# Query projection in a bank of the scores and last of the three, and the maxima of four heads subtracted by VectorE in place of TensorE

**Profiler page.** The page is one execution under the profiler, slowest core; times in us unless marked ns, Lnnn a source line. Parts: engine busy times, 40 slices in busy tenths (PEclk is TensorE's granted clock), DMA queues, the critical chain, the costliest instruction groups (busy, mean ns, idle before and its releaser), DMA issues.

```text
span 668.5 us, 20740 instructions
## 1 busy us (share of the span) xinstructions
PE 630.0 (94%) x6044; PEld 548.4 (82%) x6044; DVE 508.6 (76%) x1845; ACT 463.5 (69%) x1235; POOL 443.2 (66%) x572
## 2 busy tenths in 40 slices
PE   3999999999999999999999979999999999999991
PEld 1777877777878788778777768999999999999991
DVE  5577778889887788888788766777766666678876
ACT  2566677777777777777777766766455555588887
POOL 6444334467777777777777777777777777566663
PEclk9999999999999999999999998999999999999997
DMA  4121561172352322222112412345333223356787
GB/s 112 21 56 28 152 175 23 26 189 49 43 117 38 76 51 51 68 43 46 38 38 47 98 56 65 92 110 124 89 93 90 81 89 91 90 180 176 201 270 226
DMA packets 104505, 61.96 MB, mean 93 GB/s; under 512 B 57698, under 2 KB 93924, under 8 KB 104420
## 3 DMA queue, kind: packets, MB, share of 16 engines
q1 hardware_dynamic: 95200, 42.96, 27.7%
q0 software_dynamic: 8768, 17.86, 8.0%
q10 hardware_dynamic: 452, 0.15, 0.1%
HBM read 30.33 MB, written 24.07 MB: 81 GB/s over the span
## 4 chain that ended last, share of the span: by engine, by line
PE 80%; DVE 9%; issue 5%; ACT 3%; DVEq 1%; POOL 0%; ACTq 0%; POOLq 0%
PE pair_ps L1588 16%; PE pair_ps L1435 8%; PE av_ps L1452 7%; PE s_ps L1425 5%; PE s_ps L1402 5%; PE s_ps L1572 4%; PE s_ps L1574 4%; PE s_ps L1573 4%; PE misc_ps L1517 4%; PE av_ps L1449 4%; PE pair_ps L1495 3%; PE misc_ps L1478 3%; PE misc_ps L1519 2%; PE misc_ps L1555 2%; PE misc_ps L1472 2%
## 5 line engine op out<-in xcount | busy, mean ns | idle before, releaser
L707 POOL DMA_INDIRECT expert_out<-late,row_now x142 | 148.5, 1046 | 57.6 <-issue 37.7
L863 ACT ACTIVATE late<-s_ps,late 128x256 f32<-128x256 f32 x284 | 111.2, 475 | 59.4 <-PE s_ps L1574 58.0
L685 POOL DMA_INDIRECT routed<-soon x128 | 129.5, 1012 | 33.6 <-issue 32.0
L1588 PE MATMUL pair_ps<-late 128*128 128x128 f32 x1136 | 139.0, 276 | 0.3 <-ACT late L863 0.3
L1588 PEld LDWEIGHTS pair_ps<-late 128*128 128x128 f32 x1136 | 133.6, 193 | 0.5 <-ACT late L863 0.5
L654 POOL TENSOR_TENSOR rstd<-mean_var,half_power 128x2 f32<-128x2 f32 (+1 forms) x69 | 49.5, 717 | 108.4 <-DVE mean_var L1117 108.1
L968 DVE TENSOR_REDUCE mx<-s_ps 128x8 fp32r<-128x616 f32 x128 | 102.2, 798 | 10.3 <-PE s_ps L1402 8.4
L763 ACT ACTIVATE soon<-pair_ps 128x512 f32<-128x512 f32 x128 | 76.4, 597 | 38.7 <-PE pair_ps L1435 37.0
L1572 PE MATMUL s_ps<-km 128*128 128x256 f32 x284 | 86.2, 303 | 0.0
L1435 PE MATMUL pair_ps<-ident,soon 128*128 128x128 f32 x512 | 80.8, 281 | 0.7 <-ACT soon L763 0.7
L1573 PE MATMUL s_ps<-km 128*128 128x256 f32 x284 | 80.6, 284 | 0.0
(11 more groups left out here) (205 smaller groups left out, 1481.2 us busy)
## 6 DMA issues: line engine op xcount, KB each, us to landing
late<-routed SPq DMA_DIRECT2D x71, 129.0 KB
soon<-expert_out SPq DMA_DIRECT2D x16, 512.0 KB, 4.8
km<-kst SPq DMA_DIRECT2D x248, 19.2 KB
xs<-in_x SPq DMA_DIRECT2D x8, 512.0 KB, 5.0
arena<-in_L_ffn_W SPq DMA_DIRECT2D x2, 2048.0 KB, 9.0
out_x<-xs SPq DMA_DIRECT2D x16, 256.0 KB
expert_out<-late,row_now POOLq DMA_INDIRECT x142
soon<-v_rows SPq DMA_DIRECT2D x128, 3.2 KB
```

The lines of the kernel that those rows point to most:

```text
L685: nc.gpsimd.indirect_dma_start(out=routed, out_offset=bass.IndirectOffsetOnAxis(ap=nrow[:, d, c, D + 1:D + 2].bitcast(I32), axis=0), in_=n ...
L707: nc.gpsimd.indirect_dma_start(out=expert_out, out_offset=bass.IndirectOffsetOnAxis(ap=row_now[:, u, s_:s_ + 1], axis=0), in_=yb[:, u, s_, ...
L863: nc.scalar.activation(hT[:, v, c, :], st_ps[:, v, c // 2, (c % 2) * TILE:(c % 2 + 1) * TILE], ACT.Gelu_apprx_tanh, bias=wbuf[:, v, O_B1 + ...
L1588: last = nc.tensor.matmul(pair_ps[:, u % 2, s_ * D:(s_ + 1) * D], hT[:, u % 2, c, s_ * 128:(s_ + 1) * 128], wbuf[:, u % 2, O_W2 + c * D:O_ ...
```

**Old kernel.**

| | us |
|---|---|
| median of 3 runs | 671.08 (670.66 to 672.06) |
| the profiled execution | 670.22 |
| its span in the trace | 668.5 |

**Task.**

```python
def reference(x, ctx_512, g_xattn, g_ffn, ...):
    x = x + tanh(g_xattn[0]) * xattn(layernorm(x), ctx_512, ctx_512, Wq, bq, Wk, bk, Wv, bv, Wo, bo)
    x = x + tanh(g_ffn[0]) * ffn(layernorm(x), Wg, bg, W1, b1, W2, b2)
    return x

def xattn(q, k, v, ...):             # x: (64, 128, 128), ctx_512: (64, 77, 64)
    qh = heads(q @ Wq + bq); kh = heads(k @ Wk + bk); vh = heads(v @ Wv + bv)
    attn = softmax(einsum('bhqd,bhkd->bhqk', qh, kh) / sqrt(8))
    return merge(einsum('bhqk,bhkd->bhqd', attn, vh)) @ Wo + bo

def ffn(x, ...):                     # top 2 of 8 experts, 128 -> 512 -> 128, gelu between
    ...
```

**Change tried.**

- The projection of the queries goes to free columns of the first bank of the scores (`q_ps`), after the output projection and the logits in TensorE's order, with a semaphore of its own. It waits for the exponentials of the first half of element k-1.
- VectorE finishes the output projection and the logits before the queries' second part; both now wait for the semaphore of those two projections alone.
- The maxima of the last four heads (the fourth bank) are subtracted in place by VectorE, with a tensor_tensor on PSUM right after the maxima of the second half. TensorE subtracts those of the third bank alone.

```diff
+        q_ps = s_ps[:, 0, CH * LK:CH * LK + T]
...
                 def exponentials(x):
                     b = k - 1
                     act.wait_ge(less_done, 2 * b + (x + 1))
+                    if x == 1:
+                        act.wait_ge(last_less_done, b + 1)
...
-                    act.wait_ge(proj_ps, k + 1)
+                    act.wait_ge(query_ps, k + 1)
                     at(act, s_done, 2 * k - 2)
-                    nc.scalar.activation(qst[:, u % 2, 0, :], misc_ps[:, 0:T], ACT.Identity,
+                    nc.scalar.activation(qst[:, u % 2, 0, :], q_ps, ACT.Identity,
                                          bias=bq_col[:, 0:1]).then_inc(qh_done, 1)
...
+                def last_less_maxima():
+
+                    b = k - 1
+                    dve.wait_ge(max_done, 2 * b + 2)
+                    now = s_ps[:, 3, 0:CH * LK].rearrange("q (r k) -> q r k", k=LK)[:, :, 0:KV]
+                    nc.vector.tensor_tensor(now, now, mx[:, 1, CH:2 * CH].bitcast(F32).unsqueeze(2).broadcast_to([T, CH, KV]),
+                                            ALU.subtract).then_inc(last_less_done, 1)
...
                 if has(k, 1):
                     maxima(1)
+                    last_less_maxima()
                 if has_group(k, u):
                     routing_mid(group(u, turn))
-                if has(k, 0):
-                    dve.wait_ge(qh_done, k + 1)
-                    nc.vector.scalar_tensor_tensor(out=qst[:, u % 2, 1, :], in0=misc_ps[:, 0:T], scalar=bq_col[:, 0:1],
-                                                   in1=qst[:, u % 2, 0, :].bitcast(F32), op0=ALU.add,
-                                                   op1=ALU.subtract).then_inc(q_done, 1)
                 if has(k, 3):
                     b = k - 3
-                    dve.wait_ge(proj_ps, k + 1)
+                    dve.wait_ge(proj_ps, k - 2)
...
                 if has(k, 5):
                     b = k - 5
-                    dve.wait_ge(proj_ps, k + 1)
+                    dve.wait_ge(proj_ps, k - 2)
...
+                if has(k, 0):
+                    dve.wait_ge(qh_done, k + 1)
+                    nc.vector.scalar_tensor_tensor(out=qst[:, u % 2, 1, :], in0=q_ps, scalar=bq_col[:, 0:1],
+                                                   in1=qst[:, u % 2, 0, :].bitcast(F32), op0=ALU.add,
+                                                   op1=ALU.subtract).then_inc(q_done, 1)
...
-                    for t in range(2):
+                    for t in range(2 - x):
                         last = nc.tensor.matmul(
                             s_ps[:, 2 * x + t, 0:CH * LK], neg_ident[:, :],
...
-                    if has(k, 0):
-                        if isinstance(k, int) and k == 0:
-                            pe.wait_ge(q_weights_in, 32)
-                        last = nc.tensor.matmul(misc_ps[:, 0:T], wq[:, :], tT[:, 0:T], start=True, stop=True)
...
-                    last.then_inc(proj_ps, 1)
+                    if has(k, 3) or has(k, 5):
+                        last.then_inc(proj_ps, 1)
+                    if has(k, 0):
+                        if isinstance(k, int) and k == 0:
+                            pe.wait_ge(q_weights_in, 32)
+                        if has(k, 1):
+                            pe.wait_ge(exp_done, 2 * k - 1)
+                        nc.tensor.matmul(q_ps, wq[:, :], tT[:, 0:T], start=True, stop=True,
+                                         skip_group_check=True).then_inc(query_ps, 1)
```

More of the change, by code:

```diff
@@ L253, in flamingo @@
         proj_ps = sem("proj_ps")
+        query_ps = sem("query_ps")
         qh_done = sem("qh_done")
@@ L258, in flamingo @@
         less_done = sem("less_done")
+        last_less_done = sem("last_less_done")
         exp_done = sem("exp_done")
```

**Estimate beforehand.** The prediction took TensorE to bound the attention loop. From 671.1 us it took 8.6 for the matmuls and 3 for the wait, giving 659.5, then kept 1.5 back: 661 us, range 655 to 668.

**After the run.** Change in run time: -1.3%.

| | before | after |
|---|---|---|
| median, us | 671.0 (670.66 to 672.06) | 662.42 (660.85 to 663.63) |
| ratio | | 0.9866, 95% interval 0.9839 to 0.9894 |
| span of the profiled execution, us | 668.5 | 659.1 |

A forecast was written before the change was run, and what follows sets the result against it.

The forecast's parts named there:

- kept 1.5 us back: Attention steps with routing work on VectorE: the new subtraction comes late there; 1.5 us held back from the forecast saving.
- The loop is bound by TensorE.: Attention loop, some 370 of 668.5 us: TensorE's chain of waits is almost unbroken, while VectorE and ScalarE idle each step.
- One matmul fewer gives 0.135 us a step, 8.6 us.: TensorE in the attention steps: dropping one of four subtracting matmuls saves 0.135 us a step, 8.6 us over 64 steps.
- The wait at the head of the next step gives back 0.05 us a step, 3 us.: Keys' matmuls, held by VectorE's logits: logits come about 0.4 us earlier, returning 0.05 us a step, 3 us in all.
- VectorE's idle 0.69 us a step takes the 0.48 us.: VectorE before the queries' subtraction: idle 0.69 us a step; the new 0.48 us subtraction and moved operations hardly pass it.
- The rival: Attention steps: VectorE, 91% busy, becomes the bound, each step losing 0.1 us beyond the matmul saved; about 677 us; slower 0.10.

**Why the forecast time was right and its sum was not.**

The forecast was 661 us (655 to 668) and the kernel took 662.42, 8.6 us less than before. The sum behind it put 8.6 us on the 64 matmuls that TensorE no longer does and 3 us on the move of the queries, and kept 1.5 us back for steps in which VectorE's new operation comes late. The runs turn this round. The main cause of the gain is the move: with the queries moved alone the kernel took 661.65 us against 671.32 before in the same runs (ratio 0.9858), all that the whole change gains. With the subtraction moved to VectorE alone it took 673.71 us, 0.3% slower.

- **"The loop is bound by TensorE."** This first step failed where it mattered. The chain of waits ran through TensorE almost without a break, but one piece in each step was a wait in disguise: the keys' matmuls stood with 0.51 us where they need 0.26, since the shared PSUM bank was still being read. The path was: projections on TensorE, the queries' copy on ScalarE (0.38 us), then on VectorE the queries' second part, the output projection and the logits, then the next keys or values. TensorE's own work beside that path was only 0.20 to 0.25 us a step shorter, and that difference was booked in its own row, so its rows looked full. Once the queries are moved, the steps without routing work do run at TensorE's pace.
- **"One matmul fewer gives 0.135 us a step, 8.6 us."** The size of the matmul was right (two take 0.27 us on the chain), its worth was not. As long as the path over the shared bank sets the step, a shorter TensorE only waits longer: with this part alone, steps without routing work kept their 5.70 and 5.84 us. Behind the move it gives 0.04 to 0.13 us in such steps (5.45 and 5.63 us with the queries moved alone, 5.41 and 5.50 with the matmul left out too) and nothing in the steps in which routing work is heavy. With the query moved and the matmul dropped without any work on VectorE in its place, the kernel took 659.47 us, 2 us less than with the move alone, with intervals that overlap. In that kernel TensorE is idle for 3.7 of the 180 us from 180 to 360, against 2.1 with the move alone, which suggests that a part of the matmuls' time became waiting again; for what was not traced.
- **"The wait at the head of the next step gives back 0.05 us a step, 3 us."** This is the term of the sum that was mis-sized. It gave 0.20 to 0.25 us in steps without routing work (5.83 to 5.63, 5.70 to 5.45). The row for it was there, 0.23 us of held weight load and 0.51 in place of 0.26 us on the chain; the discount, that other waits would take the rest, had no row behind it. With VectorE's old order put back and all else of the move kept, the time was 678.07 us, 6.2 more than the kernel before in the same runs: what pays is that the logits no longer stand behind the queries on VectorE.
- **"VectorE's idle 0.69 us a step takes the 0.48 us."** The cost was right, 0.486 us measured, but the idle time was counted in the old order. The move itself uses up more than half of it: with the queries moved alone 9.8 us were left ahead of the queries' second part over 32 steps, 0.31 us a step, less than the new operation. With the whole change 2.6 us are left. Nor is the idle time the same in every step. Of eight steps looked at one by one, two also have routing work and the values' copy on VectorE, and there the new operation showed: 6.01 and 6.06 us with the whole change, 5.64 and 5.83 with the operation left out. By the medians it costs 3 us, a little more than the matmul gives, which is why the whole change is no faster than the move alone. The same operation made twice took 686.13 us in a single run, 0.37 us more for each step: there is no room for more.
- **Not foreseen:** the first two steps lost 1.95 us. In the first (1.06 us) the query matmul waits for ScalarE's exponentials, little stands ahead of it on TensorE, and TensorE idled 0.93 us for them. In the second (0.89 us) TensorE's matmuls kept the double length that they have at first until about 27.6 us, in place of 24.7. How long this lasts differs between the kernels: that step took 6.56 us before, 7.41 with the subtraction moved to VectorE alone, 7.45 with the whole change, 8.12 with the queries moved alone, in one profile each. So the second loss is not shown to come from the wait.
- **The rival** (VectorE becomes the bound in every step, 677 us) did not come true, but it was near in kind: of the eight steps looked at, it holds in two.

The total came out right by luck, because two errors were nearly equal: too much on the matmul, too little on the wait. By the medians, added in this order, the move gave 9.7 us (3 in the sum), the matmul 2.2 (8.6 in the sum), and the operation on VectorE took back 3.0 (1.5 in the sum): 8.9 us together against the 10.1 that were forecast.

**What to carry to other kernels.**

Before a removed instruction is priced as time, ask whether its engine is really the bound: a matmul group that takes longer than another of its shape at the same speed may be waiting, even if the chain books it as work, and the path over other engines that releases it is what has to become shorter. A buffer that several products share is free only when the last reader is done, so the one with the longest way to its reader should have its own place, and the short readers go first. Idle time to be filled is to be read step by step, not as a mean, and as the rest of the change leaves it: the fullest steps decide what an extra operation costs.

**What the runs showed of the hardware.**

The routing operation that follows the new subtraction became slower, though its shape is the same. VectorE's group, 180 to 360 us (before at L1019: 215 ns), and, from one step, GpSimd's and VectorE's instructions:

```profile
L1032 DVE TENSOR_TENSOR onehot<-onehot,rank_now 128x64 f32<-128x64 f32 x4 | 1.8, 449 | 0.0
```

```profile
209.26 0.60 POOL L666 TENSOR_TENSOR soon<-xs,mean_var 128x256 f32 x1
```

```profile
209.46 0.49 DVE L1032 TENSOR_TENSOR onehot<-onehot,rank_now 128x64 f32<-128x64 f32 x1
...
210.13 0.28 DVE L1166 TENSOR_TENSOR xs<-misc_ps,xs 128x128 f32<-128x128 f32 x1
```

The operation has two inputs in SBUF; it starts while GpSimd's operation on SBUF runs and ends 0.09 us after that one ends (209.95 against 209.86). The projection's sum (L1166) has one input in PSUM, ran beside a GpSimd operation as well (L673, 210.04 to 210.68), and kept its 0.28 us. Before the change the routing operation of the same step ran beside GpSimd's operation on 128x2 elements (L654) and took 0.21 us. The Trainium skill, "SBUF — State Buffer", section "SBUF: two separate sides", says that a VectorE operation with two SBUF inputs and a GpSimd operation that reads SBUF hold one pair of ports in turn, each for its whole length. By that rule, the trace agrees for GpSimd's operation on 128x256 elements (L666), and does not for the one on 128x2 (L654), beside which nothing was held up. Other runs moved the two apart. With the subtraction left out, the routing operation starts before this GpSimd operation and its mean is 216 ns. With the subtraction made twice it starts 0.06 us before one of GpSimd's operations on 128x256 elements in three steps and takes 0.22 us; in three others it starts 0.13 to 0.16 us after one and takes 0.53 to 0.57 us. In the 15 cases of the three kernels with the subtraction in which it starts during such an operation, it ends 0.08 or 0.09 us after that one ends. So the meeting in time is shown as the cause; that the ports are what is shared rests on the page. My estimate is that of the 0.37 us that the step from 33 loses to the subtraction, this accounts for up to 0.23 (449 - 215 ns). Other routing operations of VectorE shifted as well, in both directions: a copy of 128x8 elements, which has a single input, went from 161 to 476 ns (L1033 before, L1046 after), and a comparison of 128x64 elements from 402 to 304 ns (L1015 before, L1028 after).

At the start of the kernel TensorE's matmuls have double length. Twelve score matmuls took 1.15 us at 17.5 and at 23.6 us before the change, against 0.70 later, and the double length lasted to about 24.7 us before and to about 27.6 after, while the granted clock shown for these stretches is 1.00. No run tried to shorten this.
